# Keys and mixing by array halves in a first layer, and a new order of steps in the attention behind it

### Which function is being tuned?

```python
x = x + _L0_gnn_ref(_layernorm(x), adj, ...)   # first layer
x = x + _L0_ffn_ref(_layernorm(x), ...)        # first attention, then 8 experts
x = x + _L1_gnn_ref(_layernorm(x), adj, ...)
x = x + _L1_ffn_ref(_layernorm(x), ...)        # 8 experts

# x: 128 frames x 64 nodes x 128 channels
def _L0_gnn_ref(x, ...):        # 8 heads of 16
    q, k, v = split(x @ w_qkv)
    attn = softmax(where(adj > 0, q @ k.T / sqrt(16), -1e9))
    x = layernorm(x + attn @ v) * g1 + b1
    return layernorm(x + relu(x @ w1 + b1) @ w2 + b2) * g2 + b2
def _L0_ffn_ref(x, ...):        # 4 heads, 2 key/value heads of 32
    h = rmsnorm(x, ln1_w)
    q, k, v = rope(h @ wq.T), rope(h @ wk.T), h @ wv.T
    x = x + softmax(causal(q @ k.T / sqrt(32))) @ v @ wo.T
    flat = rmsnorm(x, ln2_w)
    probs = softmax(flat @ router_w.T)         # the logits, 8 experts
    tp, ti = top_k(probs, 2)
    # each row then goes through its two experts, and x is added
```

### Which lines change?

In the first layer the keys of the two frames of a pair were made with zero-padded copies of the weights (`wk`, filled by GpSimd) and summed in PSUM; now the unpadded weights, 64 columns wide, write each frame's keys to its own half of the partitions. The mixing products, eight a pair, run alternately in the two halves in place of four and four. In the attention, `norm` (dividing by the sum of the soft maximum) of group g-1 and `out_ms` of group g-2 stand behind the soft maximum of group g; before, `norm(g)` and `out_ms(g-1)` ended the step. The logits of both groups of a batch are formed in odd steps only, and the calls are put in another order on TensorE, ScalarE and VectorE, with the waits for the shared bank of the transposes to fit.

```diff
@@ first layer @@
-                    if i == 0:
-                        pe.wait_ge(wk_ready, 5)
...
-                            ins = pe.matmul(kv[:, j, :, :], wk[:, j, f, :], xTv[:, :, f, :], start=(j == 0 and f == 0),
-                                            stop=(f == 1), skip_group_check=True)
+                            ins = pe.matmul(kv[64 * f:64 * f + 64, j, :, :], wqkv[:, C + 64 * j:C + 64 * j + 64], xTv[:, :, f, :],
+                                            start=(j == 0), stop=True, skip_group_check=True)
...
-                    for f in range(2):
-                        for hp in range(4):
+                    for hp in range(4):
+                        for f in range(2):
...
-                def own_k():
-                    pool.memset(wk[:, :, :, :], 0.0).then_inc(wk_ready, 1)
...
@@ -1253,8 +1239,10 @@
                 pe.wait_ge(setup, 9)
                 for done in free_T:
                     pe.wait_ge(*done)
-            if i > 3:
-                pe.wait_ge(*fT_ready.before(i, turns=4))
+            if i % 2 == 0:
+                pe.wait_ge(*yT_ready.now(i - 3))
+            elif i > 3:
+                pe.wait_ge(*fT_ready.now(i - 4))
             pe.wait_ge(*h_ready.now(i, PG - 1))
             for p in range(PG):
                 ins = pe.transpose(bT[:, 128 * p:128 * p + 128], h[:, p, :], ident[:, :])
@@ -1332,6 +1320,8 @@
                 return
             if runs(i + 2):
                 pe.wait_ge(*hT_ready.now(i + 2))
+            elif i % 2 == 0:
+                pe.wait_ge(*yT_ready.before(i))
             else:
                 pe.wait_ge(*fT_ready.before(i, turns=2))
             pe.wait_ge(*y_ready.now(i, 3))
@@ -1354,6 +1344,7 @@
                 return
             if runs(i + 1):
                 pe.wait_ge(*yT_ready.now(i + 1))
+            pe.wait_ge(*fT_ready.before(i))
             pe.wait_ge(*flat_ready.now(i, PG - 1))
             for p in range(PG):
                 ins = pe.transpose(bT[:, 128 * p:128 * p + 128], flat[b // 2][:, PG * (b % 2) + p, 0:C], ident[:, :])
@@ -1370,17 +1361,23 @@
         def step(g, b, h):
             scores(g)
             head_T(g + 1)
+            probs_T(g, 0)
+            project(g + 1)
             out_T(g - 1)
+            probs_T(g, 1)
+            out_product(g - 1)
             if b % 2 == 0 and runs_batch(h - 2):
                 R.tensor_rank(pe, h - 2, bR)
-            project(g + 1)
-            out_product(g - 1)
-            flat_T(g - 2, (b - 2) % 4)
-            probs_T(g, 0)
-            probs_T(g, 1)
-            logits(g - 2, h - 1, b)
-            turned_T(g + 1)
-            mix(g, b % 2)
+            if b % 2:
+                flat_T(g - 3, (b - 3) % 4)
+                turned_T(g + 1)
+                logits(g - 3, h - 1, b - 1)
+                flat_T(g - 2, (b - 2) % 4)
+                mix(g, b % 2)
+                logits(g - 2, h - 1, b)
+            else:
+                turned_T(g + 1)
+                mix(g, b % 2)
         return step
 
     def scalar(act):
@@ -1480,16 +1477,22 @@
             act.activation(fT[:, :], bT[:, :], ACT.Copy, scale=ln2w[:, 0:1]).then_inc(fT_ready.sem, 1)
 
         def step(g, b, h):
+            exp(g, 0)
             head_T(g + 1)
+            probs_T(g, 0)
+            exp(g, 1)
             out_T(g - 1)
-            exp(g, 0)
-            out_flat(g - 2, h - 1, (b - 2) % 4)
-            exp(g, 1)
-            flat_T(g - 2)
-            probs_T(g, 0)
             probs_T(g, 1)
-            head_v(g + 1, 1 - b % 2)
-            turned_T(g + 1)
+            if b % 2:
+                out_flat(g - 2, h - 1, (b - 2) % 4)
+                flat_T(g - 3)
+                head_v(g + 1, 1 - b % 2)
+                flat_T(g - 2)
+                turned_T(g + 1)
+            else:
+                head_v(g + 1, 1 - b % 2)
+                turned_T(g + 1)
+                out_flat(g - 2, h - 1, (b - 2) % 4)
             head_h(g + 2)
             out_squares(g - 1)
         return step
@@ -1593,19 +1596,19 @@
         def step(g, b, h):
             soft(g, 0)
             soft(g, 1)
-            if b % 2 == 0 and runs_batch(h - 2):
-                R.vector_rows(dve, h - 2, bR)
-            head_vn(g + 2)
+            out_ms(g - 2)
+            norm(g - 1)
             rotate(g + 1, 0)
             rotate(g + 1, 1)
             rotated(g + 1, 0)
             rotated(g + 1, 1)
             out_x2(g - 1)
+            if b % 2 == 0 and runs_batch(h - 2):
+                R.vector_rows(dve, h - 2, bR)
+            head_vn(g + 2)
+            head_stats(g + 3)
             if b % 2 == 1 and runs_batch(h - 1):
                 R.vector_choose(dve, h - 1, bR, True)
-            head_stats(g + 3)
-            norm(g)
-            out_ms(g - 1)
         return step
 
     def gpsimd(pool):
```

More of the change, by code:

```diff
@@ L273, in phase_gnn0 @@
         hsel = sb("hsel", [128, H0 // 2])
-        wk = sb("wk", [128, 2, 2, 128])
         w1 = sb("w1", [128, C])
@@ L305, in phase_gnn0 @@
         v_zero = take_semaphore(ctx, nc, "g0_v_zero")
-        wk_ready = take_semaphore(ctx, nc, "g0_wk_ready")
         gate = sig("gate")
@@ L845, in step @@
                     head_rs(g + 3)
-                    if g == -3:
-                        own_k()
                     if g == -2:
```

### What does the profiler show before the change?

One profiled execution on the slowest core, in us unless ns is written; L12 is line 12 of the kernel. 1 busy time (PEld: TensorE's weight loads), 2 busy tenths in 40 slices (PEclk: granted clock), 3 DMA queues, 4 the chain that ended last, 5 costly groups with the idle time before them and its releaser, 6 DMA issues. The chain is left out here.

```text
span 1581.4 us, 32069 instructions
## 1 busy us (share of the span) xinstructions
PE 1225.4 (77%) x8608; PEld 1051.3 (66%) x8608; DVE 921.4 (58%) x3425; ACT 730.4 (46%) x1776; POOL 786.2 (50%) x790
## 2 busy tenths in 40 slices
PE   6999999648887872399999993757673299999960
PEld 4777777437776872288888883646462299999950
DVE  4788877757878674155555554688865022222218
ACT  5767767326756671133333331544441145455520
POOL 3466555631466567344444442167776355555530
PEclk9999999859979795699999996888876699999985
DMA  7100000000001012366666662122211377777749
GB/s 183 15 2 2 1 2 2 1 0 1 25 30 35 31 37 71 104 191 200 191 202 189 200 189 84 54 71 80 68 42 58 115 231 222 234 226 229 230 138 290
DMA packets 136499, 169.08 MB, mean 107 GB/s; under 512 B 17744, under 2 KB 107728, under 8 KB 136400
## 3 DMA queue, kind: packets, MB, share of 16 engines
q1 hardware_dynamic: 101648, 123.46, 27.0%
q0 software_dynamic: 17408, 35.95, 6.4%
q10 hardware_dynamic: 17344, 8.49, 1.9%
HBM read 123.47 MB, written 44.37 MB: 106 GB/s over the span
## 5 line engine op out<-in xcount | busy, mean ns | idle before, releaser
L1721 POOL DMA_INDIRECT rows<-m_yb,m_dsti x288 | 275.7, 957 | 331.0 <-DVE m_dsti L1860 282.4
L1748 PE MATMUL psum<-m_xT,m_w 128*128 128x256 f32 (+1 forms) x864 | 201.2, 383 | 1.3 <-ACT m_xT L1792 1.3
L1807 ACT ACTIVATE m_sg<-psum,m_w 128x256 f32<-128x256 f32 x288 | 119.1, 471 | 131.8 <-PE psum L1753 130.9
L1800 ACT ACTIVATE m_sg<-psum 128x256 f32<-128x256 f32 (+1 forms) x216 | 82.7, 383 | 191.9 <-PE psum L1748 139.6
L1748 PEld LDWEIGHTS psum<-m_xT,m_w 128*128 128x128 f32 (+1 forms) x864 | 149.5, 180 | 29.2 <-ACT m_xT L1792 1.9
L1050 POOL DMA_INDIRECT dispatch<-common_v,a1r_pos x128 | 128.8, 1007 | 44.8 <-issue 43.0
L1050 POOL DMA_INDIRECT dispatch<-g_flat,g1r_pos x128 | 126.0, 985 | 50.0 <-issue 37.1
L1827 DVE TENSOR_TENSOR m_yb<-psum,m_w 128x256 f32<-128x256 f32 x72 | 30.6, 425 | 206.1 <-PE psum L1763 206.1
L1763 PE MATMUL psum<-m_w,m_sg 128*128 128x128 f32 x1152 | 140.5, 275 | 0.6 <-DVE m_yb L1827 0.6
L1753 PE MATMUL psum<-m_xT,m_w 128*128 128x256 f32 x576 | 137.9, 383 | 1.5 <-ACT m_xT L1790 1.5
L1843 DVE TENSOR_TENSOR m_hT<-psum,m_sg 128x256 f32<-128x256 f32 (+1 forms) x216 | 91.5, 423 | 75.6 <-ACT m_sg L1800 73.0
(11 more groups left out here) (247 smaller groups left out, 2736.2 us busy)
## 6 DMA issues: line engine op xcount, KB each, us to landing
m_w<-in_c_wall SPq DMA_DIRECT2D x72, 578.0 KB, 3.7
m_w<-in_c_wall SPq DMA_DIRECT2D x72, 533.0 KB, 3.6
m_xg<-dispatch SPq DMA_DIRECT2D x144, 130.0 KB, 3.6
g1c_y<-rows SPq DMA_DIRECT2D x32, 256.0 KB
fin_y<-rows ACTq DMA_DIRECT2D x32, 256.0 KB, 6.5
rows<-m_yb,m_dsti POOLq DMA_INDIRECT x288, 2.8
dispatch<-nobody SPq DMA_DIRECT2D x32, 130.0 KB, 3.4
out<-x SPq DMA_DIRECT2D x16, 256.0 KB, 5.9
```

Of the source, the lines that this page charges most:

```text
L1721: pool.indirect_dma_start(out=rows_out, out_offset=bass.IndirectOffsetOnAxis(ap=dsti[j][:, t:t + 1], axis=0), in_=yb[j][:, t, :], in_offse ...
L1748: i = pe.matmul(bank[0:cn, TILE * m:TILE * m + TILE], w[j][:, HID * m + c0:HID * m + c0 + cn], xT[j % 2][:, :], start=(m == 0), stop=True, ...
L1800: act.activation(sg[j % 2][0:cn, k, :], up_banks[j % 2][k][0:cn, 0:TILE], ACT.Silu)\
L1807: act.activation(sg[j % 2][0:cn, k, :], bank[0:cn, TILE * (k % 2):TILE * (k % 2) + TILE], ACT.Gelu, bias=w[j][:, b1:b1 + 1]).then_inc(act_ ...
```

### How fast was the old version?

| | before |
|---|---|
| time, median of 3 | 1584.71 us |
| profiled execution | 1583.55 us, span 1581.4 us |
| granted TensorE clock, mean | 0.881 |
| TensorE busy | 1225.4 us (77%) |
| VectorE busy | 921.4 us (58%) |
| ScalarE busy | 730.4 us (46%) |
| GpSimd busy | 786.2 us (50%) |

### Faster or slower?

Change in run time: +0.73%.

The changed kernel takes 1596.31 us (median of 10 runs, 1586.50 to 1599.21), the kernel before on the same chips 1584.02 us (median of 10); the ratio is 1.0073, with a 95% interval of 1.0055 to 1.0091.

A forecast was written before the change was run, and what follows sets the result against it. TensorE was taken as close to the bound in the first layer, VectorE's soft maxima a little behind; choosing held up attention's odd steps. 1584.7 - 13 (first layer) + 16 (attention) = about 1588 us, between 1567 and 1606.

The forecast's parts named there:

- keys by halves: First layer, TensorE: key products written by halves of the array fall from 1.89 to 1.15 us a group, saving 0.7 us.
- the mixing loses 0.25 us a pair: First layer, TensorE: alternating halves save about 0.25 us of the mixing's 0.91 us a pair, 1.0 us for four.
- the term of 0.8 us a group: First layer: of 1.7 us saved, some 0.8 lie on the path; over 16 groups, 13 us off.
- 13.8 us for an even step: Attention's loop: an even step comes to 13.8 us, which is VectorE's work.
- 19.3 for an odd one: Attention's loop, between soft maxima: 10 us to key transposes, 1.1 for these, 4.6 for TensorE's following work, 3.6 for choosing.
- the term of 1 us a pair for the clock: Attention's loop: the 33.1 us pair gets perhaps 1 us more where the clock falls in the new gap.
- The old pairs: Attention's loop before the change: pairs taken as about 32 us, stalls for landed scatters and low clock included.
- not 16: Attention's loop: some 2 us lost a pair, 16 us over eight pairs.
- The reason put in front: Attention's odd steps: choosing needs the second logits, is last on VectorE, takes 3.6 us, and the next soft maximum stands behind it.
- The other side: Attention: no scatter holdups in even steps, full TensorE clock, 31 us pairs, about 1564 us; faster by over 0.2% had 0.37.

### Why was the prediction right, and where its steps were not?

The forecast was slower, 1588 us, with 1567 to 1606 us as the range; the time is 1596.31 us, 12 us above the kernel before where 3 had been forecast. Direction and range held; the terms of the sum did not all hold, and the near hit is in part luck, as errors of opposite sign met in it.

**The main cause.** The kernel got slower because the attention's new order moved the flat rows' work (the rows that go to the experts: ScalarE's scaling of them, TensorE's transposes, their copies, the logits by which experts are chosen) from where it ran in the shadow of the soft maximum and the rotation to the path between rotation and the next scores, in every odd step. With that work early again in odd steps and the second logits ahead of the mixing, and everything else of the change kept, the kernel took 1554.08 us, against 1596.31 with the whole change and 1584.02 before. The second logits ahead of the mixing, without the early flat work, gave 1594.25 us. Later odd steps, from soft maximum to soft maximum, took 21.4 to 22.8 us with the whole change and 15.2 to 15.6 with the flat work early, as before the change (15.5 to 15.9 in three of four); one, at low clock, took 19.0. Even steps were 13.2 us in both new kernels, where the kernel before took 17.1 to 20.0, partly in waits for landed scatters. Over four pairs the even steps gained 22.0 us and the odd ones lost 27.8, so that the gain hid most of the loss. The attention's new tail adds to the loss, as told below.

**First layer: saved work right, gain mis-sized.** The forecast was that keys by halves come to 1.15 us and the mixing loses 0.25 us a pair; they measured 1.08 and 0.25 to 0.30. These two are right. The Trainium skill says of this, in "TensorE: Matmul & The Clock Gate" (section "Part 3: Packing small matmuls — row/col tiling"), that products whose outputs lie in different column groups of the array can run at the same time; this trace agrees, with 1.89 us down to 1.08 for the same eight passes of 256 columns. The failed step is the term of 0.8 us a group, 13 us in all, that was to lie on the path. A group got 0.26 us shorter (17.80 to 17.54), and the first layer's part alone gave 1580.93 us against 1584.75 before on the same chip: 3.8 us in place of 13. This gap of 9 us is about as much as the forecast lay too low. VectorE's unbroken run of soft maxima and norms is 14.7 us of the group, and most of TensorE's 1.8 us turned into waits of its own (its transposes of probabilities waited 21.4 us for ScalarE between 60 and 280 us, against 9.1 before).

**Attention's loop: intervals right, clock mis-sized, reason too narrow.** Forecast were 13.8 us for an even step and 19.3 for an odd one at full clock. Measured were 13.2 and, in the kernel with the attention's part alone, 19.1 in the one later odd step at full clock (granted clock 1.00 up to its second logits); an early odd step of the whole change, without scatters, took 18.1. The later odd steps, at low clock in their second half, took 21.4 to 22.8. So the step was forecast well, and the term of 1 us a pair for the clock was too small: in the kernel with the attention alone the clock made 2.9 to 4.1 us of an odd step (22.0 to 23.2 against 19.1). The old pairs were not 32 us but 34.0 (430.4 to 566.6 us in the trace, four pairs), so that the loss in the loop was 7.5 us in the profiled execution, and 10.7 and 13.2 us in the traces of two other kernels with the same order in the loop (the attention's part alone, and the whole change with the last steps as before), not 16. The reason put in front was that choosing stands ahead of the next soft maximum. In the kernel after it does end last (497.91 us, with the soft maximum at 497.83). But two paths lead from the key transposes to the soft maximum, one by logits and choosing, one by mixing and scores: with the second logits ahead of the mixing, choosing ended 1.9 us before the next soft maximum could start, which waited for its scores, and the kernel still took 1594.25 us. Both paths carry the flat work.

**How the clock comes in.** In the odd step of the kernel after from 476.39 us on, TensorE waited 2.5 us for ScalarE's value copies, and the mixing behind that took 3.52 us in place of 1.90, at a granted clock of 0.50 (1.2 GHz against 2.4 GHz). With the flat work early that wait was 0.34 us and the mixing 1.98 us, at a granted clock of 1.00. Odd steps with scatters of both orders exist at both levels: with the flat work late 19.1 us at full clock and 21.4 to 23.2 with a low second half, with it early 15.2 to 15.6 us at full clock and 19.0 with a low second half. An estimate from these steps: the order costs 2.4 to 4.2 us an odd step at either level, and the low clock 2.3 to 4.1 us. The Trainium skill, in "TensorE: Matmul & The Clock Gate" (section "HAM oscillation — how this bites in real kernels"), describes waits for a DMA that recur in each turn of a loop, so that each turn begins at the low clock. These traces agree that the fall recurs, in each of the five pairs of the kernel after between 400 and 580 us; its place differs, as a pair begins at full clock (mixing 1.90 us in its even step) and falls in the odd step, where the wait is for ScalarE. No run held the clock and changed only the order, and two of the four cases rest on one step each, so this split stays an estimate.

**Not foreseen: the tail and the hand-over.** From the last key copy to the first expert product the kernel got 9.3 us longer (75.1 to 84.4), and this part of the loss was not in the sum at all. With the last steps in the old manner the kernel took 1590.51 us, 5.8 us less than with the whole change: ranking and the logits of two groups in one step come late for the last batch, where no later group covers them. Which of the two costs more was not tried. Against it, the hand-over from the first layer got 5.4 us shorter (69.3 to 63.9); it belongs to the attention's order (64.2 with that alone, 69.0 with the new first layer alone). Why was not tried. Here is the luck: for the attention 16 us were forecast, all in its loop, and its part alone cost 14.6 us (1599.33 against 1584.75), but in its trace that is 10.7 us in the loop, 13.5 in the tail and 5.1 back in the hand-over.

**The other side.** Named was a loss of the scatter waits and steady full clock, 31 us a pair and 1564 us. Half of it came about: even steps fell to 13.2 us without those waits. The steady full clock did not, but the kernel with flat work and logits early has it from 424 to 500 us (granted clock 1.00): even and odd steps of 13.2 and 15.2 us, 28.4 a pair, and 1554 us.

### What carries over to other kernels?

When a step of a software pipeline is reordered, list for each piece of side work what it ran behind before, and what it will stand ahead of after; ScalarE's copies cost TensorE time that way though neither engine has more to do. Batching side work into every second step makes the other steps fast (13.2 us here) but pays only if it still runs in a gap, and the last batch then needs an order of its own where nothing covers it (5.8 us here). Taking work from an engine with high busy share gives little if another one's unbroken chain is nearly as long: 1.8 us a group off TensorE gave 0.26.

### What did the runs show of the hardware?

More busy time did not mean more work: TensorE was busy for 145.45 us with 929 matmuls of the attention after, and for 141.10 us with 1033 of them with early logits, at granted clocks of 0.85 and 0.92. Between 400 and 580 us the granted clock fell in every pair of steps of the kernel after, though TensorE's longest wait for another engine there was 2.8 us. The wait alone does not decide it: with the attention's part alone, one odd step had the same wait of 2.8 us ahead of its key transposes and its mixing took 1.90 us, where the others' took 3.5. The low clock cost about as much as the order did: an odd step with the flat work early took 19.0 us where the clock fell to 0.51 and 15.2 to 15.6 where it stayed at 1.00.
